# Re-dealt transform steps, a written-out threshold search, and three element-wise steps moved from DVE to ACT

### What is the reference?

```python
x  = L0_hidden_states                                # (16, 256, 128)
xn = layernorm(x)
x  = x + bidirectional_mamba_with_fft_branch(xn) + mixture_of_experts(xn)
xn = layernorm(x)
x  = x + delta_rule_attention(xn) + fp4_gated_ffn(xn)
# Mamba: conv, SiLU, scan h = exp(delta*A)*h + delta*B*x with 32 states, in two directions
# FFT branch: fft2, 5-tap conv over 512 channels, SiLU, ifft2, |.| times max(SiLU(z)), layernorm
# experts: 4096 tokens, top 2 of 8 experts, each keeps its 1280 tokens of highest weight
# delta rule: q, k divided by their norms, o divided by its root mean square per head
def fp4_quant_dequant(x):                            # blocks of 16
    scale = max(max(abs(xb)) / 6, 1e-12)
    return GRID[searchsorted(MID, abs(xb / scale))] * sign(xb) * scale
ffn = fp4(silu(fp4(x) @ Wg) * (fp4(x) @ Wu)) @ Wd    # inner width 352
```

### Which lines change?

In `mamba_fft` the 76 transform matmuls of a turn are dealt over the 16 units by another list, `fold` moves from unit 8 to unit 10, and two multiplications or additions that wait for the last turn's sums (`take`) move from before `drive` in unit 1 to after it. In `moe_route` the loop of the search is written out, with the bit masks of all 15 steps set by POOL beforehand, so that the shift of the masks and the clearing of the step semaphore go. In `layer1` three operations of DVE are done by ACT: the squares of `o`, the squares of q and k, and the magnitudes of `h` before the second fp4 rounding.

```diff
...
     ROW = 2 * L
     UNITS, NB = 16, 4
 
-    FFT_STEPS = [4, 3, 7, 7, 7, 6, 6, 4, 0, 4, 4, 4, 4, 6, 6, 4]
+    FFT_STEPS = [4, 3, 3, 4, 8, 4, 7, 6, 5, 0, 0, 6, 8, 8, 5, 5]
     PRE = (0, 2, 4, 6, 8, 10, 12, 14)
     with ExitStack() as ctx:
         sb, ps, sem = makers(nc, ctx, "m")
...
                 e = int(np.searchsorted(limits, n))
                 ends[j] = e + 1 - (limits[e] - n) / FFT_STEPS[e]
         assert max(ends.values()) <= UNITS
-        PARTS1, PARTS0, MAXZ, FOLD = 5, 14, 9, 8
+        PARTS1, PARTS0, MAXZ, FOLD = 5, 14, 9, 10
         END_ACT, END_DVE = (2.05, 3.05), (1, 2, 3)
 
         with nc.Block() as block:
...
                     hs = h[:, un % NB]
                     dve.tensor_tensor(hs[:, 0:2, :], hs[:, 0:2, :], hs[:, 2:4, :], ALU.add).then_inc(pre_done, 1)
 
-                def finish(i, s):
+                def take(i, s):
                     if s == END_DVE[0]:
                         wait(sum_done, i * UNITS + UNITS)
                         wait(job_ready, seq(i, OUT) + 1)
                         dve.tensor_tensor(y[:], psY[:], sz[:], ALU.mult).then_inc(y_taken, 1)
                         wait(fft_evicted, i * FJOBS + FJOBS)
                         dve.tensor_tensor(V[:], Z[:, :, 0, :], Z[:, :, 1, :], ALU.add).then_inc(z_taken, 1)
+
+                def finish(i, s):
                     if s == END_DVE[1]:
                         dve.wait_ge(mod_ready, i + 1)
                         link(dve.tensor_reduce(stat[:, 2, :], V[:], AX.X, ALU.add))
...
                             halve(i, s - 1)
                         if s == 0 and has_last and UNITS - 1 in PRE:
                             halve(i - 1, UNITS - 1)
+                        if has_last:
+                            take(i - 1, s)
                     dve.sem_clear(dve_step)
                     done[0] = 0
 
...
                 if UNITS - 1 in PRE:
                     halve(NPAIR - 1, UNITS - 1)
                 for s in END_DVE:
+                    take(NPAIR - 1, s)
                     finish(NPAIR - 1, s)
 
 
...
         pos = sb("pos", [P, 2, NT], I32)
         m, w = sb("m", [P, 3, NT]), sb("w", [P, 3, NT])
         kept, dest = sb("kept", [P, 2, NT]), sb("dest", [P, 2, NT])
-        bits = sb("bits", [P, 2, 3, NE], I32)
+        STEPS = 15
+        bits = sb("bits", [P, STEPS, 2, 3, NE], I32)
         thr, cand, acc = sb("thr", [P, NE], I32), sb("cand", [P, 3, NE], I32), sb("acc", [P, 3, NE], I32)
         t3, cnt3 = sb("t3", [P, 3, NT, NE]), sb("cnt3", [P, 3, NE])
         cnt, need, first = sb("cnt", [P, NE]), sb("need", [P, NE]), sb("first", [P, NE])
...
                     pool.sem_clear(semaphore)
                 pool.memset(zeros[:], 0.0).then_inc(const_ready, 1)
                 pool.memset(ones[:], 1.0).then_inc(const_ready, 1)
-                for k, (added, step) in enumerate(((1, 1), (2, 3), (3, 1))):
-                    pool.memset(bits[:, 0, k, :], added << 28)
-                    ins = pool.memset(bits[:, 1, k, :], step << 28)
+                for i in range(STEPS):
+                    for k, (added, step) in enumerate(((1, 1), (2, 3), (3, 1))):
+                        pool.memset(bits[:, i, 0, k, :], added << 28 - 2 * i)
+                        ins = pool.memset(bits[:, i, 1, k, :], step << 28 - 2 * i)
                 ins.then_inc(const_ready, 1)
                 pool.wait_ge(slots_zeroed, 16)
                 with pool.Fori(0, NT // (2 * G)) as i:
...
 
                 dve.wait_ge(const_ready, 3)
                 dve.sem_clear(step_done)
-                with dve.Fori(0, 15) as i:
-                    done[0] = 0
-                    link(dve.tensor_tensor(cand[:], thr[:].unsqueeze(1).broadcast_to([P, 3, NE]), bits[:, 0], ALU.bitwise_or))
+                done[0] = 0
+                for i in range(STEPS):
+                    link(dve.tensor_tensor(cand[:], thr[:].unsqueeze(1).broadcast_to([P, 3, NE]), bits[:, i, 0], ALU.bitwise_or))
                     link(dve.tensor_tensor(t3[:], key[:].unsqueeze(1).broadcast_to([P, 3, NT, NE]),
                                            cand[:].bitcast(F32).unsqueeze(2).broadcast_to([P, 3, NT, NE]), ALU.is_ge))
                     dve.tensor_reduce(cnt3[:], t3[:].rearrange("p k n e -> p k e n"), AX.X, ALU.add).then_inc(count_ready, 1)
                     dve.wait_ge(count_summed, i + 1)
                     link(dve.tensor_scalar(acc[:], psC[:], float(CAP), -1.0, ALU.is_ge, ALU.mult))
-                    link(dve.tensor_tensor(acc[:], acc[:], bits[:, 1], ALU.bitwise_and))
+                    link(dve.tensor_tensor(acc[:], acc[:], bits[:, i, 1], ALU.bitwise_and))
                     for k in range(3):
                         link(dve.tensor_tensor(thr[:], thr[:], acc[:, k, :], ALU.bitwise_xor))
-                    link(dve.tensor_scalar(bits[:], bits[:], 2, None, ALU.logical_shift_right))
-                    dve.sem_clear(step_done)
-                done[0] = 0
                 thrf = over_n(thr[:].bitcast(F32))
                 link(dve.tensor_tensor(gt[:], key[:], thrf, ALU.is_gt))
                 dve.tensor_reduce(cnt[:], by_e(gt[:]), AX.X, ALU.add).then_inc(count_ready, 1)
...
     SLOTS = 2 * (NL + 2)
 
 
-    AT = dict(dve_sq=0, act_rms=1, dve_on=1, pe_oT=2, act_oT=2, pe_y=3, dve_res=4, act_std=5, dve_ln=6,
-              pe_xqT=4, act_xqT=4, pe_gu=6, act_gu=6, dve_gu=6, pe_hT=14, act_hT=14, pe_down=15, dve_down=15,
-              pe_proj=1, act_proj=1, act_silu=8, pe_tok=9, act_tok=9, dve_nsq=10, act_norm=11, dve_norm=11, pe_fm=13, act_fm=13)
+    AT = dict(dve_sq=0, act_osq=0, act_rms=1, dve_on=1, pe_oT=2, act_oT=2, pe_y=3, dve_res=4, act_std=5, dve_ln=6,
+              pe_xqT=4, act_xqT=4, pe_gu=6, act_gu=6, act_abs=8, dve_gu=6, pe_hT=14, act_hT=14, pe_down=15, dve_down=15,
+              pe_proj=1, act_proj=1, act_silu=8, pe_tok=9, act_tok=9, act_nsq=9, dve_nsq=10, act_norm=11, dve_norm=11, pe_fm=13, act_fm=13)
     CONV = (2, 5, 6)
 
     XQ, HQ = {0: 1, 1: 4, 2: 3, 3: 6}, {7: 1, 8: 2, 9: 3, 10: 1, 11: 2, 12: 2, 13: 3}
...
                             copy(o[:, 2 * s + ck, :], bank[:, A[s], P:2 * P]).then_inc(s_["o_out"], 1)
 
                 def tail(i, slot):
+                    if slot == AT["act_osq"]:
+                        wait("o_out", 4 * i + 4)
+                        act.activation(osq[:], o[:], ACT.Square).then_inc(s_["rms_root"], 1)
                     if slot == AT["act_rms"]:
                         wait("rms_sq", i + 1)
                         act.activation(rs[:, 1, :], rs[:, 0, :], ACT.Sqrt).then_inc(s_["rms_root"], 1)
...
                             if n > 1:
                                 wait("h_out", G * i + n - 1)
                             act.activation(g[:, n % 2, :], bank[:, 4 + 2 * (n % 2), 0:FI], ACT.Silu).then_inc(s_["g_out"], 1)
+                    if slot == AT["act_abs"]:
+                        wait("h_out", G * i + G)
+                        wait("hT_ready", G * i)
+                        act.activation(a[:], flat(h[:]), ACT.Abs).then_inc(s_["g_out"], 1)
                     if slot == AT["act_hT"]:
                         for n in range(G):
                             wait("hT_ready", G * i + n + 1)
...
                             if n == 0:
                                 wait("late_out", i)
                             copy(tok[:, n, 0:3, :], bank[:, 4 + n, 0:3 * P].rearrange("p (j t) -> p j t", j=3)).then_inc(s_["tok_out"], 1)
+                    if slot == AT["act_nsq"]:
+                        wait("tok_out", 4 * i + 4)
+                        act.activation(sq[:], tok[:, :, 0:2, :], ACT.Square).then_inc(s_["norm_root"], 1)
                     if slot == AT["act_norm"]:
                         wait("norm_sq", i + 1)
                         act.activation(ss[:], ss[:], ACT.Sqrt).then_inc(s_["norm_root"], 1)
...
                     oh = o[:].rearrange("p n (h d) -> p (n h) d", d=AD)
                     if slot == AT["dve_sq"]:
                         wait("o_out", 4 * i + 4)
-                        link(dve.tensor_tensor(osq[:], o[:], o[:], ALU.mult))
+                        wait("rms_root", 2 * i + 1)
                         link(dve.tensor_reduce(rs[:, 0, :], osq[:].rearrange("p n (h d) -> p (n h) d", d=AD), AX.X, ALU.add))
                         dve.tensor_scalar(rs[:, 0, :], rs[:, 0, :], 1.0 / AD, EPS, ALU.mult, ALU.add).then_inc(s_["rms_sq"], 1)
                     if slot == AT["dve_on"]:
-                        wait("rms_root", i + 1)
+                        wait("rms_root", 2 * i + 2)
                         link(dve.reciprocal(rs[:, 0, :], rs[:, 1, :]))
                         link(dve.tensor_tensor(oh, oh, bcast(rs[:, 0, :], AD), ALU.mult))
                         dve.tensor_tensor(oh, oh, grms_s[:].unsqueeze(1).broadcast_to([P, 16, AD]), ALU.mult).then_inc(s_["on_ready"], 1)
...
                         link(dve.reciprocal(st[:, 3, :], st[:, 2, :]))
```

(16 more changed lines are left out.)

### What does the profiler show before the change?

One profiled execution on the slowest core, in us unless ns is written; L12 is line 12 of the kernel. 1 busy time (PEld: TensorE's weight loads), 2 busy tenths in 40 slices (PEclk: granted clock), 3 DMA queues, 4 the chain that ended last, 5 costly groups with the idle time before them and its releaser, 6 DMA issues. The chain is left out here.

```text
span 2560.8 us, 27131 instructions
## 1 busy us (share of the span) xinstructions
PE 2005.1 (78%) x8841; PEld 1222.3 (48%) x8841; DVE 1924.6 (75%) x1922; ACT 1153.2 (45%) x1989; POOL 1048.3 (41%) x680
## 2 busy tenths in 40 slices
PE   3611959989899898997989988502899999999996
PEld 3300823334333343343433433201688887887886
DVE  5720037998989989898998989667678777877866
ACT  2000445655556555565565654233334434443432
POOL 0045006656756567566675666401122113113121
PEclk9955979999999999999999999755899999999998
DMA  7001322333323333233322423062000000000000
GB/s 275 9 18 53 113 105 94 126 113 127 122 96 136 105 132 117 99 141 113 127 104 102 148 110 112 25 175 74 13 1 22 20 0 20 20 0 20 16 3 15
DMA packets 110373, 206.44 MB, mean 81 GB/s; under 512 B 10504, under 2 KB 87491, under 8 KB 93296
## 3 DMA queue, kind: packets, MB, share of 16 engines
q1 hardware_dynamic: 104432, 196.16, 21.9%
q0 software_dynamic: 5888, 9.61, 1.9%
HBM read 181.98 MB, written 27.26 MB: 82 GB/s over the span
## 5 line engine op out<-in xcount | busy, mean ns | idle before, releaser
L402 POOL TENSOR_TENSOR m_h<-m_h,m_crow 128x1024 f32<-128x1024 f32 x256 | 596.0, 2350 | 441.2 <-DVE m_h L714 291.1
L721 DVE TENSOR_TENSOR_SCAN m_h<-m_dA,m_h 128x1024 f32<-128x1024 f32 x256 | 571.7, 2275 | 59.3 <-ACT m_dA L500 54.6
L651 PE MATMUL m_psY<-m_h,mc_ident 128*128 128x512 f32 x768 | 369.8, 619 | 59.6 <-DVE m_h L727 55.2
L500 ACT ACTIVATE m_dA<-m_delta,m_negA 128x510 f32<-128x510 f32 x512 | 325.7, 678 | 141.0 <-DVE m_h L721 139.7
L714 DVE TENSOR_TENSOR m_h<-m_brow,m_dx 128x2048 f32<-128x2048 f32 x128 | 339.8, 2655 | 7.5 <-PE m_psY L651 7.1
L617 PE MATMUL m_psF<-m_G,mc_wf 128*128 128x512 f32 x640 | 298.1, 613 | 6.2 <-ACT m_Z L511 6.2
L651 PEld LDWEIGHTS m_psY<-m_h,mc_ident 128*128 128x128 f32 x768 | 149.1, 197 | 246.0 <-issue 170.6
L1541 PE MATMUL a_bank<-a_XT,a_M 128*128 128x128 f32 (+1 forms) x1536 | 199.1, 273 | 35.3 <-DVE a_XT L1884 34.5
L617 PEld LDWEIGHTS m_psF<-m_G,mc_wf 128*128 128x128 f32 x640 | 122.2, 195 | 177.8 <-issue 165.0
L1541 PEld LDWEIGHTS a_bank<-a_XT,a_M 128*128 128x128 f32 (+1 forms) x1536 | 173.4, 183 | 55.3 <-DVE a_XT L1884 50.7
L1541 PE MATMUL a_bank<-a_QT,a_X 128*128 128x128 f32 (+1 forms) x1536 | 174.3, 267 | 0.0
(11 more groups left out here) (326 smaller groups left out, 3354.7 us busy)
## 6 DMA issues: line engine op xcount, KB each, us to landing
m_brow<-bc_scratch SPq DMA_DIRECT2D x64, 1024.0 KB, 4.8
m_crow<-bc_scratch SPq DMA_DIRECT2D x64, 1024.0 KB, 4.7
cr_convw<-in_convw SPq DMA_DIRECT2D x1, 5120.0 KB, 23.1
e_w<-in_w SPq DMA_DIRECT2D x16, 256.0 KB, 2.9
slots_scratch<-r_zeros SPq DMA_DIRECT2D x1, 2560.0 KB, 10.0
e_xs<-slots_scratch SPq DMA_DIRECT2D x8, 320.0 KB, 5.1
rows_scratch<-e_ys POOLq DMA_DIRECT2D x8, 320.0 KB, 4.4
xrows<-in_x SPq DMA_DIRECT2D x4, 512.0 KB, 5.3
```

The source lines that it names most:

```text
L402: pool.tensor_tensor(hs, hs, crow[:, g % 2, 2 * k:2 * k + 2, :], ALU.mult).then_inc(hc_done, 1)
L500: ins = act.activation(dA[:, e % 2, n, :, 1:], dr, ACT.Exp, scale=negA[:, r, k:k + 1])
L651: mm = pe.matmul(psY[:, c, :], lhsT=ident[:], rhs=turned(h[:, un % NB, n, :]), start=False, stop=un >= 14 and n == last - 1)
L721: dve.tensor_tensor_scan(hq, dA[:, k].rearrange("p n s l -> p (n s l)"), hq, 0.0, ALU.mult, ALU.add).then_inc(scan_done, 1)
```

### How fast was the old version?

| | before |
|---|---|
| median of 3 executions | 2558.19 us (2556.44 to 2562.94) |
| the profiled execution | 2562.55 us, span 2560.8 us |
| PE busy | 2005.1 us (78%) |
| DVE busy | 1924.6 us (75%) |
| ACT busy | 1153.2 us (45%) |
| POOL busy | 1048.3 us (41%) |
| mean transform matmul (L617, 128x512, m_G) | 613 ns, x640 |
| mean state-sum matmul (L651, 128x512) | 619 ns, x768 |

### What happened to the run time?

The edit saved 1.5% of the run time.

The changed kernel took 2522.39 us (median of four executions, 2517.94 to 2526.1) beside 2559.93 us for the kernel before (four, 2556.44 to 2562.94). The ratio is 0.9853, with a 95% interval of 0.983 to 0.9877: 37.5 us, or 1.5%, faster. The forecast was 2490 us, from 2455 to 2530 us.

A forecast was written before the change was run, and what follows sets the result against it. DVE was taken to set the pace in the Mamba layer; gains of three successive stages add up: 45 (Mamba) + 12 (search) + 11 (delta) = 68 us off 2558, about 2490 us, range 2455 to 2530 us.

The forecast's parts named there:

- The search: Routing search: the next candidate's 0.69 us delay per step and the 2.8 us mask shift are on the chain; 12 us gained.
- The delta layer: Delta layer: DVE loses 22 us of work to ACT, whose new work precedes the level copies; half counted, 11 us.
- The Mamba layer: Mamba layer: fold's 28.7 us wait goes nearly whole, plus some 20 us of the other waits; 45 us in all.
- the 20 us from the gate's and the scans' waits: Mamba layer: some 20 us saved of the other 91 us of waits, scans 59.3 us and gate's multiplication 31.4 us.
- Units 2 and 3 hold 13 matmuls of 0.61 us each: Mamba layer, PE: about 13 matmuls of some 0.61 us in these units make ACT's exponentials late; new list gives 9 and 10.
- The rest comes back as new waits on PE: Mamba layer: waiting beyond the 45 us gained stays, or returns as new waits on PE; no separate size given.

### Why the prediction came out right, with one term over three times too large

The direction and the range held: 37.5 us were gained where 68 were forecast. That 2522.39 us lies inside the range is owed in part to its width: it reaches 40 us above the forecast, and 32 us of one term were missing. The sum had three terms.

- *The search, 12 us, because the mask shift and the gap behind it lie on the chain.* Right. With the written-out search alone the kernel took 2547.7 us, 11.3 us less than before, and a step lasted 4.48 instead of 5.38 us.

- *The delta layer, 11 us, half of the 22 us that DVE loses.* Right within what is measured. With the three operations moved alone the kernel took 2549.33 us, 9.2 us less (5.6 to 12.8). The other half came back as DVE's waiting for PE before the copies that end each level of the inversion, 57.2 us before and 68.8 us with the move. The chain of levels runs through PE, ACT, PE and DVE, and the 57.2 us say that DVE wasn't the late one everywhere even before. The half was an estimate without a working, and that it fits is partly luck. Its reason, that ACT's new work delays the level copies, isn't shown: behind the square of `o` ACT stood waiting for PE for 3.13 us in the trace of this run.

- *The Mamba layer, 45 us: fold's wait of 28.7 us goes nearly whole, and 20 us of the other waits with it.* Wrong in size, and this is where the missing gain lies. With the Mamba part alone the kernel took 2546.08 us, 12.6 us less (8.2 to 16.6). The step that failed is the one that took fold's wait as gained because fold comes two units later and its matmuls only one. Fold did stop waiting, but the late ones were ACT and PE ahead of it: the SiLU of the spectrum, on which fold waited, stands ahead of exponentials in ACT's fixed order, and the scan right ahead of fold needs those. That scan, of unit 10, now waits 31.1 us in all, and from unit 6 to unit 11 a turn took 48.6 us before and 48.4 after. With the SiLU left out of the changed kernel (1.91 us of ACT per turn) this stretch took 46.5 us, unit 10's waits fell to 15.4 us, and the kernel took 2512.75 us, 9.6 us less. The second step that failed is the 20 us from the gate's and the scans' waits. The gate's fell by 21.7 us, but the scans' rose from 59.3 to 97.4 us, more than fold's 28.7: beside unit 10's, those of unit 14, 28.0 us instead of 2.3, are made by the new deal, and those of unit 5 are 9.3 us longer. With the inverse stages of the changed kernel dealt 8, 4, 8, 6, 6 instead of 6, 8, 8, 5, 5 unit 14's waits went and the kernel took 2507.95 us, 14.4 us less. Some 1.7 of the 3.8 us of a wait of unit 14 were TensorE's clock: an inverse stage begun after PE had stood still for 3.41 us took 5.40 us at a mean granted clock of 0.69, and the same four matmuls 3.70 us at 1.00. The forecast had no term for that.

- *Units 2 and 3 hold 13 matmuls of 0.61 us each.* The price was a third too low. The 0.61 us was the mean of one record, and each of these matmuls leaves two: the state sums have 768 / 8 = 96 records per turn for the 48 matmuls in the code. Eight records of the transform, four matmuls, took 3.70 us together in the trace before, 0.93 us each. A unit of 13 matmuls is about 12 us of PE, as long as DVE's longest units, and PE was busy for 1098.3 of the 1252.7 us from the first to the last scan. Lightening units 2 and 3 did help, in a place that the forecast didn't name: ACT's square root of the variance came in time, and the 13.4 us that the reciprocal in unit 3 waited went. Units 1 to 3 took 37.3 us per turn before and 33.4 after. With the gate's multiplication moved alone, the old deal left in place, the reciprocal's wait grew to 24.4 us instead, and the kernel gained only 7.4 us of the 20.0 us by which the gate's wait fell.

- *The rest comes back as new waits on PE.* By the record the scans wait for ACT, with PE behind it. And half of the idle time that DVE lost in this layer (28.7 us) came back as longer instructions: without fold's wait ahead of it the multiplication of `drive` for unit 9 meets POOL's multiplications and takes 5.10 us instead of 2.29, 22.4 us in all, while an addition that now stands behind a wait takes 13.4 us less in all. Since a scan waits for ACT right behind that `drive`, its extra time need not have cost anything; no run shows what it costs.

The main cause of the measured 37.5 us is therefore three small gains: the search's chain shortened by 0.90 us in each of 15 steps (11.3 us alone), the gate's and the variance's waits in units 1 to 3 of the Mamba layer, 3.9 us per turn, 2.8 of which units 4, 5 and 11 to 15 lost again (12.6 us with the Mamba part alone), and half of DVE's relief in the delta layer (9.2 us). They add up to 33.1 us, which agrees with 37.5 us within the intervals. That the fold moved brought nothing that the runs can show: its stretch took 48.6 us per turn before and 48.4 after. It wasn't tried by itself, so this is read from the traces. The mean granted clock of the layer rose too, from 0.95 to 0.97, but PE's busy time in it fell by only 4.1 us, 1107.9 to 1103.8; what that is worth at the end stays open.

### What carries over to other kernels?

A wait belongs to the engine that is late, not to the instruction that stands waiting. Before an instruction is moved to hide its wait, look at what the late engine does next in its fixed order: if the waiting engine needs that too, the wait only changes its place. Where one PSUM tile serves a row of stages, let each stage's copy-out come ahead of the long work of the engine that copies; here another deal of the same 32 matmuls was worth 14 us. And where an engine's wait is taken away, look at what ran on the other engines meanwhile: 22 us of `drive` came back that way.

### What was not expected of the hardware?

DVE's addition of two SBUF operands of 128x1024 took 1.20 us alone and some 3.63 us beside two of POOL's multiplications, while the scan (one operand in PSUM) kept to 2255 to 2292 ns in all eight traces, POOL busy or not. The Trainium skill, page SBUF — State Buffer, section SBUF: two separate sides, says that a DVE instruction with two SBUF inputs and a GpSimd instruction that reads SBUF exclude one another at a shared port for a whole instruction. By that rule the addition that started at 959.79 us waits for POOL's multiplications and then needs its 1.20 us. The trace agrees: the pair ended at 957.66 + 4.67 = 962.33 us and the addition at 963.42 us. It had to wait for both of the pair, though it had started before the second. The `drive` of unit 9 agrees: POOL's pair ended at 1060.05 + 4.67 = 1064.72 us, `drive`, 2.29 us otherwise, at 1066.87 us. So in the run with the other deal about half of the removed waiting time, 17.0 of 32.3 us, came back as longer instructions.
